# Edge stage of a graph-attention layer: sums in three parts, exponentials in two SBUF buffers, running maxima by a scan

**Trace summary.** The page is one execution under the profiler, slowest core; times in us unless marked ns, Lnnn a source line. Parts: engine busy times, 40 slices in busy tenths (PEclk is TensorE's granted clock), DMA queues, the critical chain, the costliest instruction groups (busy, mean ns, idle before and its releaser), DMA issues.

```text
span 2329.2 us, 42823 instructions
## 1 busy us (share of the span) xinstructions
PE 1770.3 (76%) x12098; PEld 1545.2 (66%) x12098; DVE 1762.0 (76%) x5422; ACT 1553.7 (67%) x3225; POOL 1181.6 (51%) x1167
## 2 busy tenths in 40 slices
PE   6526666666666666666665899999399999999998
PEld 5414444444444455444544788889399999999998
DVE  7359999999999999999999688887455555555554
ACT  3366766677666677666773678787376666666665
POOL 3377777777777777777760134444222222222223
PEclk9757777777777777777777899999699999999999
DMA  7767777777777667766763223322735346435432
GB/s 233 196 183 213 214 213 205 200 208 210 213 222 200 194 200 210 224 196 200 201 189 123 66 80 107 98 86 70 252 47 121 48 115 155 88 48 155 84 48 37
DMA packets 276607, 358.07 MB, mean 154 GB/s; under 512 B 118918, under 2 KB 208863, under 8 KB 271635
## 3 DMA queue, kind: packets, MB, share of 16 engines
q1 hardware_dynamic: 211954, 202.64, 27.9%
q0 software_dynamic: 63840, 151.61, 27.7%
q10 hardware_dynamic: 576, 1.09, 0.2%
HBM read 464.93 MB, written 95.79 MB: 241 GB/s over the span
## 4 chain that ended last, share of the span: by engine, by line
PE 44%; DVE 33%; issue 12%; POOL 3%; DVEq 3%; ACT 3%; DMA 2%; SPq 0%; ACTq 0%; POOLq 0%
PE bank L1147 12%; PE bank L1148 12%; PE bank L1149 12%; DVE edge_mem L1018 5%; PE bank L950 4%; DVE win_mem L1044 4%; DVE edge_sum L1063 2%; POOL edge_mem L764 2%; DVE win_mem L1040 2%; DVE win_mem L982 2%; DVEq L979 2%; DVE old L979 2%; DVE piece_lo L1143 2%; DVE seg_max L1055 1%; DVE layer_rounded L1143 1%
## 5 line engine op out<-in xcount | busy, mean ns | idle before, releaser
L764 POOL DMA_INDIRECT edge_mem<-node_table,src_col x880 | 838.3, 953 | 288.7 <-issue 252.8
L950 PE MATMUL bank<-edge_mem 128*128 128x264 f32 x1760 | 528.3, 458 | 10.1 <-DVE win_mem L1044 5.1
L1147 PE MATMUL bank<-expert_rounded 128*128 128x256 f32 x1792 | 508.5, 284 | 27.9 <-DVE expert_rounded L1143 27.9
L1148 PE MATMUL bank<-expert_rounded 128*128 128x256 f32 x1792 | 508.2, 284 | 0.0
L1149 PE MATMUL bank<-expert_rounded 128*128 128x256 f32 x1792 | 508.2, 284 | 0.0
L950 PEld LDWEIGHTS bank<-edge_mem 128*128 128x128 f32 x1760 | 379.3, 225 | 124.0 <-issue 45.1
L1882 POOL DMA_INDIRECT out<-expert_mem,slot_tok x112 | 174.1, 1555 | 499.2 <-DVE expert_mem L1819 479.2
L1147 PEld LDWEIGHTS bank<-expert_rounded 128*128 128x128 f32 x1792 | 345.2, 193 | 28.2 <-issue 25.7
L1143 DVE TENSOR_TENSOR expert_rounded<-expert_mem,expert_rounded 128x512 fp32r<-128x512 f32 x280 | 193.9, 693 | 215.7 <-ACT expert_rounded L1869 142.5
L1869 ACT ACTIVATE expert_mem<-bank,par 128x256 f32<-128x256 f32 x448 | 224.1, 500 | 196.5 <-PE bank L1149 196.5
L1148 PEld LDWEIGHTS bank<-expert_rounded 128*128 128x128 f32 x1792 | 345.2, 193 | 0.0
(11 more groups left out here) (236 smaller groups left out, 3772.1 us busy)
## 6 DMA issues: line engine op xcount, KB each, us to landing
expert_rounded<-split_w SPq DMA_DIRECT2D x228, 1024.0 KB
edge_mem<-step_place SPq DMA_DIRECT2D x55, 512.0 KB, 7.3
split_w<-piece_hi SPq DMA_DIRECT2D x72, 256.0 KB
split_w<-piece_lo SPq DMA_DIRECT2D x72, 256.0 KB
piece_full<-in_L_ffn_W SPq DMA_DIRECT2D x64, 256.0 KB, 5.5
expert_mem<-expert_rows SPq DMA_DIRECT2D x224, 64.0 KB, 2.7
edge_mem<-node_table,src_col POOLq DMA_INDIRECT x880
node_table<-win_mem SPq DMA_DIRECT2D x12, 544.0 KB, 4.9
```

Of the source, the lines that this page charges most:

```text
L764: pool.indirect_dma_start(gath[g % NGB][:, t, :], None, node_table, bass.IndirectOffsetOnAxis(ap=src_col[:, k, t % 2:t % 2 + 1], axis=0)). ...
L950: ins = pe.matmul(bank[4 + at % 3][:, 0:AGG], onehot[g % 2][:, 2 * k + j, :], gath[g % NGB][:, 2 * k + j, 0:AGG], start=(j == 0), stop=(j ...
L1147: pe.matmul(out_ap, s_hi, m_lo, start=start, stop=False)
L1148: pe.matmul(out_ap, s_lo, m_hi, start=False, stop=False)
```

**Starting point.**

- median of 3 runs: 2332.3 us
- profiled execution, its own time: 2330.47 us
- its span: 2329.2 us
- mean granted TensorE clock: 0.852
- busy: PE, VectorE, ScalarE, GpSimd: 76%, 76%, 67%, 51%
- first and last source-row gather start: 97.9, 1214.1 us
- last of the 440 additions to the window sums starts: 1278.0 us

**Reference program.**

```python
h = (xn @ W).reshape(N, HEADS, HEAD_DIM)            # 8 heads of 32
a_src = jnp.einsum('nhd,hd->nh', h, att_src)
a_dst = jnp.einsum('nhd,hd->nh', h, att_dst)
e = jax.nn.leaky_relu(a_src[src] + a_dst[dst], NEG_SLOPE)
emax = jax.ops.segment_max(e, dst, num_segments=N)
ee = jnp.exp(e - emax[dst])
denom = jax.ops.segment_sum(ee, dst, num_segments=N)
alpha = ee / denom[dst]
msg = h[src] * alpha[:, :, None]
agg = jax.ops.segment_sum(msg, dst, num_segments=N)
```

**Patch.**

- The node chain no longer walks through the 8 steps. ScalarE copies the old maxima of the 8 windows ahead of it and lays out the markers that tell where a step begins a new window; VectorE makes the running maxima of the group with one scan over 8 heads of 9 entries. The markers of all steps are made once, in the node stage.
- The exponentials of a group lie in one of two SBUF buffers instead of in one PSUM bank, and are computed in place. The exponential no longer waits for the weighting and the additions of the group before.
- TensorE sums steps 0 and 1 of a group in that group's own pass, steps 2 to 4 at the head of the next, and steps 5 to 7 behind the next group's edge values. VectorE adds steps 0 to 4 between the parts of the node chain, then makes the scores, and puts steps 5, 6 and 7 between segment maxima, candidates and weighted rows.
- ScalarE's widening of the one-hot matrix, its rounding of weight pieces and the end of the transposed one-hot matrix change places.

```diff
...
         win_word = sb1("win_word", [1, NG], I32)
+        reset = sb1("reset", [P, NG, GS])
         g1 = sb1("g1", [P, 2, KC])
...
         assert PB0 + 1600 + 4 * NK * EB + 16 + NK * EB // 2 <= OT0 + 2 * GT * P - P
...
         newm = sb1("newm", [P, GS, HEADS])
+        found, running = sb1("found", [P, HEADS, GS + 1]), sb1("running", [P, HEADS, GS + 1])
+        topm, reset_wide = sb1("topm", [P, GS, HEADS]), sb1("reset_wide", [P, HEADS, GS + 1])
         nodeval = sb1("nodeval", [P, GS, 2 * HEADS])
...
         edge_sum = sb1("edge_sum", [P, GT, 2 * HEADS])
-        max_sum = sb1("max_sum", [P, GS, HEADS + 1])
         rest = sb1("rest", [P, GS, 2 * HEADS])
-        shift0 = sb1("shift0", [P, GS, HEADS])
+        max_sum = rest[:, :, 0:HEADS + 1]
+        shift0 = topm
         absent = sb1("absent", [P, GS])
-        exponent = sb1("exponent", [P, GT + GS, HEADS])
-        score, scale_arg = exponent[:, 0:GT, :], exponent[:, GT:GT + GS, :]
+        exponent = [sb1(f"exponent{i}", [P, GT + GS, HEADS]) for i in range(2)]
+        wgt, scale = [e[:, 0:GT, :] for e in exponent], [e[:, GT:GT + GS, :] for e in exponent]
         piece_full = [sb1(f"piece_full{i}", [P, PIECE]) for i in range(2)]
...
...
+                pe.wait_ge(resets_made, 1)
+                pe.matmul(bank[7][:, 0:NSTEP], ones[0:1, :], reset_row[0:1, :], start=True, stop=True).then_inc(resets_spread, 1)
             if i in COLS:
...
                 dve.wait_ge(win_spread, 1)
+                step(dve.tensor_copy(win_f[:, :], bank[7][0:1, 0:NSTEP]))
                 t = step(dve.tensor_copy(win_row[:, :], bank[7][0:1, 0:NSTEP]))
                 dve.wait_ge(dve_step, t)
+                t = step(dve.tensor_tensor(reset_row[:, 1:NSTEP], win_f[:, 1:NSTEP], win_f[:, 0:NSTEP - 1], ALU.not_equal))
+                dve.wait_ge(dve_step, t)
+                t = step(dve.tensor_scalar(reset_row[:, 1:NSTEP], reset_row[:, 1:NSTEP], -BIG, None, ALU.mult))
+                dve.wait_ge(dve_step, t)
+                dve.memset(reset_row[:, 0:1], -BIG).then_inc(resets_made, 1)
                 t = step(dve.tensor_tensor(win_delta[:, :, 1:GS], wr[:, :, 1:GS], wr[:, :, 0:1].to_broadcast([1, NG, GS - 1]), ALU.subtract))
...
                     dve.wait_ge(dve_step, t)
+            if i == 12:
+                dve.wait_ge(resets_spread, 1)
+                dve.tensor_copy(reset[:, :, :].rearrange("p g k -> p (g k)"), bank[7][:, 0:NSTEP]).then_inc(resets_kept, 1)
             if i == 6:
...
 
-        b_exp = bank[2][:, 0:(GT + GS) * HEADS].rearrange("p (t h) -> p t h", h=HEADS)
-        wgt, scale = b_exp[:, 0:GT, :], b_exp[:, GT:GT + GS, :]
         b_res = bank[3][:, 0:D]
         assert NT < NG
+        EARLY, MIDST = 2, 5
         n_small = 1 + KC + 3 + 3 * E
...
         def edges_act():
+            words = {}
+
+            def window(g, k):
...
+
+            def read_old(g):
+                if g >= 1:
+                    act.wait_ge(scale_taken, g)
+                act.copy(reset_wide[:, :, 1:GS + 1], reset[:, g, :].unsqueeze(1).to_broadcast([P, HEADS, GS]))
+                for k in range(GS):
+                    ins = act.copy(old[:, k, :], win[:, window(g, k), AGG:WROW])
+                ins.then_inc(old_read, 1)
+
+            act.wait_ge(h_kept, NT)
+            act.wait_ge(resets_kept, 1)
             act.wait_ge(cols_copied, 2 * 3)
...
                 n = g + 1
+                if 0 <= g < NG:
+                    act.wait_ge(oh_ready, g + 1)
+                    if g >= 2:
+                        act.wait_ge(summed, GS * (g - 2) + GS)
+                    act.copy(onehot[g % 2], onehot16[g % 2]).then_inc(oh_wide, 1)
                 if n < NG:
...
                     act.activation(o16, o16, ACT.Relu, scale=-1.0, bias=ones[:, 0:1]).then_inc(oh_ready, 1)
+                    read_old(n)
                     oht = onehot_t[n % 2].rearrange("p t n -> p (t n)")
...
                     act.activation(oht, oht, ACT.Abs, scale=-1.0, bias=iota_col[:, 0:1]).then_inc(oht_step, 1)
-                    for i in pieces_of(n):
-                        high_piece(i)
-                    act.wait_ge(oht_step, n + 1)
-                    act.activation(oht, oht, ACT.Relu, scale=-1.0, bias=ones[:, 0:1]).then_inc(oht_ready, 1)
                 if 0 <= g - 1 < NT:
...
                 if n < NG:
-                    values = b_cand[:, EB:EB + P].rearrange("p (j k h) -> p j k h", j=2, k=GS)
                     if n >= 1:
...
                              last_col[:, n * GS:(n + 1) * GS, :].rearrange("p k j -> p j k").unsqueeze(3))
-                    act.wait_ge(cand_turned, n + 1)
-                    act.copy(cand[:, :, :, 0, 0:HEADS], values).then_inc(cand_high, 1)
                 if 0 <= g < NG:
...
                     act.wait_ge(scored, g + 1)
-                    if g >= 1:
-                        act.wait_ge(weighted, NM * g)
-                        act.wait_ge(added, GS * g)
-                    act.activation(b_exp, exponent[:, :, :], ACT.Exp).then_inc(weights_ready, 1)
+                    act.activation(exponent[g % 2][:, :, :], exponent[g % 2][:, :, :], ACT.Exp).then_inc(weights_ready, 1)
                 if n < NG:
+                    values = b_cand[:, EB:EB + P].rearrange("p (j k h) -> p j k h", j=2, k=GS)
+                    act.wait_ge(cand_turned, n + 1)
+                    act.copy(cand[:, :, :, 0, 0:HEADS], values).then_inc(cand_high, 1)
+                    for i in pieces_of(n):
+                        high_piece(i)
                     act.wait_ge(cand_left, n + 1)
                     act.copy(cand[:, :, :, 1, 0:HEADS], cand_rest[:, :, :, :]).then_inc(cand_middle, 1)
-                if 0 <= g < NG:
-                    act.wait_ge(oh_ready, g + 1)
-                    if g >= 2:
-                        act.wait_ge(summed, GS * (g - 2) + GS)
-                    act.copy(onehot[g % 2], onehot16[g % 2]).then_inc(oh_wide, 1)
+                    act.wait_ge(oht_step, n + 1)
+                    act.activation(oht, oht, ACT.Relu, scale=-1.0, bias=ones[:, 0:1]).then_inc(oht_ready, 1)
 
...
                 if g >= 1:
-                    for k in range(GS):
+                    for k in range(EARLY, MIDST):
                         sum_step(g - 1, k)
-                        if k == 1 and g - 1 < NT:
-                            residual_product(g - 1)
-                if n < NG:
-                    pe.wait_ge(asrc_ready, n + 1)
-                    if n >= 1:
-                        pe.wait_ge(cand_left, n)
-                    for j in range(2):
-                        ins = pe.transpose(b_asrc[0:HEADS * GS, j * P:(j + 1) * P], asrc[:, j, :, :].rearrange("p k h -> p (k h)"), ident[:, :])
-                    ins.then_inc(asrc_turned, 1)
+                    if g - 1 < NT:
+                        residual_product(g - 1)
                 if 0 <= g < NG:
...
                 if n < NG:
+                    pe.wait_ge(asrc_ready, n + 1)
+                    if n >= 1:
+                        pe.wait_ge(cand_left, n)
+                    for j in range(2):
+                        ins = pe.transpose(b_asrc[0:HEADS * GS, j * P:(j + 1) * P], asrc[:, j, :, :].rearrange("p k h -> p (k h)"), ident[:, :])
+                    ins.then_inc(asrc_turned, 1)
+                if g >= 1:
+                    for k in range(MIDST, GS):
+                        sum_step(g - 1, k)
+                if n < NG:
                     pe.wait_ge(masked, n + 1)
...
                     ins.then_inc(cand_turned, 1)
+                if 0 <= g < NG:
+                    for k in range(EARLY):
+                        sum_step(g, k)
                 if n < NG:
...
                 dve.wait_ge(dve_step, t)
-                t = step(dve.tensor_tensor(newm[:, :, :], ms[:, :, 0:HEADS], absent[:, :].unsqueeze(2).to_broadcast([P, GS, HEADS]), ALU.add))
-                dve.wait_ge(dve_step, t)
-                for k in range(GS):
-                    w = window(g, k)
-                    if k:
-                        dve.wait_ge(dve_step, t)
-                    t = step(dve.tensor_copy(old[:, k, :], win[:, w, AGG:WROW]))
-                    yield
-                    dve.wait_ge(dve_step, t)
-                    t = step(dve.tensor_tensor(win[:, w, AGG:ROW], win[:, w, AGG:ROW], newm[:, k, :], ALU.max))
-                    yield
+                if g >= 1:
+                    step(dve.tensor_copy(found[:, :, 0:1], running[:, :, GS:GS + 1]))
+                t = step(dve.tensor_tensor(found[:, :, 1:GS + 1].rearrange("p h k -> p k h"), ms[:, :, 0:HEADS],
+                                           absent[:, :].unsqueeze(2).to_broadcast([P, GS, HEADS]), ALU.add))
+                yield
+                dve.wait_ge(dve_step, t)
+                dve.wait_ge(old_read, g + 1)
+                t = step(dve.tensor_tensor_scan(running[:, :, :].rearrange("p h k -> p (h k)"), reset_wide[:, :, :].rearrange("p h k -> p (h k)"),
```

(144 more changed lines are left out.)

**Outcome.** The edit cost 4.2% of the run time.

The changed kernel takes 2431.6 us, the median of 8 runs (2428.95 to 2433.8), against 2333.3 us before; the ratio is 1.042, 95% interval 1.0408 to 1.0430. It is 98 us slower. The profiled execution has a span of 2428.8 us, 99.6 us more.

What follows compares the result with a forecast made beforehand. GpSimd's gathers and VectorE together were taken to bound the edge stage. Gather waits -12, tail -14 and markers +3 summed to -23 us, giving 2309 us, range 2291 to 2337 us.

Steps and rivals of the forecast that it cites:

- GpSimd's gathers as the bound of the edge stage: Edge stage: GpSimd issues gathers back to back, 16 taking 20.02 us a group, and bounds the stage together with VectorE.
- The later stages: Stages after the edge stage: should keep their times and only start earlier.
- Waits of gathers on the sums: Edge stage, GpSimd: up to 15 us of gather waits (1116 - 1101) could be had; 12 us counted in the sum.
- The tail behind the last gather: End of edge stage: from last gather to last addition, 64 us before, estimated at some 50 us, 14 us less.
- The markers: Node stage: making the markers there costs about 3 us.
- The gathers are untouched: Edge stage, GpSimd: gathers keep the stage at 20.02 us a group, so most of 55 x 1 us cannot be had.
- the forecast 1.5 us saved: VectorE, edge stage: 2.97 us a group of copies and maxima removed, 1.1 us of small operations added, net about 1.5 us.
- The rival named: ScalarE, edge stage: nine small copies and 4 us of waits make 20.4 us a group, 2354 us; slower had chance 0.14.

**Why the prediction was wrong.**

The forecast was 2309 us, faster; the measured 2431.6 us, 98 us slower than before, lie far outside 2291 to 2337. The main cause: the exponentials, moved from PSUM to SBUF, made VectorE's multiplies hold up GpSimd's gathers, which took 124.3 us more in all (838.3 to 962.6 us).

**What held.** It named GpSimd's gathers as the bound of the edge stage, beside VectorE, and the runs confirm it: before the change 880 gathers of 0.946 us and 0.305 us of issue fill 1101 of 1116 us, and afterwards the last gather starts 116.5 us later while the span grows by 99.6 us. The later stages kept their time, as forecast (1051.3 us behind the last addition, 1051.2 before). Of the smaller terms:

- Waits of gathers on the sums, forecast at 12 us of at most 15: the 25.2 us that the forecast read as waits hold 14.3 us of issue (47 x 0.305), so some 11 us of waiting were there, and all of it went (17 stretches left, 5.2 us). Nor was 15 the most to be had: at their mean of 0.953 us the gathers and their issue filled 1107 of the 1116 us. It gained nothing, because the gathers grew by far more.
- The tail behind the last gather, forecast at 50 us, held: the last addition starts 46.9 us after it (1377.5 less 1330.6), against 63.9 before.
- The markers, forecast at 3 us, held: the first gather starts 4.2 us later (102.1 against 97.9).

**The step that failed.** "The gathers are untouched": the forecast kept them at 0.946 us each and counted the move of the exponentials from PSUM to SBUF as costing nothing. No instruction of GpSimd was changed, and VectorE's multiplies took as long as before (0.42 to 0.43 and 1.25 us), but those of the rows and of the window sums now read both inputs from SBUF. A gather that starts under such an instruction does not finish until that instruction has ended, and sometimes the next ones as well. The mean gather went from 953 to 1094 ns, which is 124 us over 880 gathers, on the engine that had no slack. From 300 to 900 us, 196 gathers that started under no instruction with two SBUF inputs were 0.5 us too long in all; 90 that started under a weight multiply were 50.4 us too long. The trace before had the sign: the gather line's longest was 1406 ns beside a median of 946, and its eight longest gathers all started under a rounding of a weight piece, which read both inputs from SBUF in that kernel too.

**The cause is shown by runs.** With the weights and five of eight scales put back in PSUM, and the new order, the scan and ScalarE's copies left as they are, the kernel took 2313.9 us. So the location of the exponentials costs 118 us in the new order, and the rest of the change is worth 0.8% (ratio 0.992, 0.9904 to 0.9937). With the weights alone put back it took 2326.5 us. In the kernel before, the move to SBUF alone cost 25 us, in a single run (2359.2 us). With the exponentials in SBUF but every wide multiply cut into four, the changed kernel took 2360.5 us, although VectorE had more work.

**The rest of the sum.** The run with most exponentials in PSUM shows what the forecast for the remainder was worth: 2313.9 against 2309 us. VectorE's busy time there is 18.0 us a group (177.8 us for 158 gathers, 16 to a group) against 19.0 before, so the forecast 1.5 us saved were 1.0. The stage still went by the gathers: 158 of them in 200 us, with 160 before. In that run the gathers themselves took 848.3 us, 10 us more than before, and this ate the idle time saved before them (9.3 us): from the first gather to the last it took 1115.1 us, with 1116.2 before. So the term of 12 us for the gathers' waits gave 1 us even there. The gain came from the tail, 46.0 us instead of 63.9, a little more than forecast, and that 2313.9 lies near 2309 is in part luck.

**The rival named.** The forecast saw the danger in ScalarE, which gets nine copies, and priced it at 2354 us (its own terms give 2357: 2332.3 + 22 + 3). It was not there: in the changed kernel ScalarE is busy 137.6 of 200 us and waits 48.2 of them for gathered rows. The eight copies of old maxima run in a string of 0.94 us. ScalarE's busy time per group grew from 14.1 to 15.5 us in the run with most exponentials in PSUM.

**Why the same move cost 25 us in the old order and 118 us in the new one.** The traces show most of it. A held gather ends 0.82 us after the instruction that held it, and 0.305 us later the next one starts, 1.12 us after that instruction's end. What counts is what VectorE runs at that moment. In the old order the second wide multiply began 0.12 us after the end of the first, so the next gather started 1.00 us into it, with 0.25 us left, and was held 0.12 us (28 of 29 passes from 300 to 900 us, 3.3 us in all). In the new order additions stand between them, the second began 0.93 us after the first's end, and the next gather started 0.20 us into it and was held 0.92 us (25 of 27 passes; with the other two, 24.2 us). That explains 21 of the 32 us by which the gathers' excess in this stretch differs between the two kernels (32.6 and 64.9 us, from unrounded lengths). The idea that the additions bring the multiplies into step with the gathers is thus right, but putting the three multiplies side by side was no cure: the kernel took 2445.2 us, because there the next gather started 0.04 us into the third multiply and was held 1.09 us, in 20 of 26 passes. In the old order less waiting and a shorter tail took up 23 us of the gathers' 54.3 (10.8 and 12.6 us).

**What stays open.** No run moved the second multiply in the new order to a moment at which the next gather misses it, so that this alone would give the time back is not shown. Nor was it settled when a held gather gets in between two such instructions and when it waits for the whole string.

A version with two PSUM buffers for all exponentials was not tried.

**To carry to other kernels.**

Before moving an operand of VectorE from PSUM to SBUF, look at whether GpSimd issues gathers at that time and has slack; the cost stands in neither engine's instruction count, and shows as a higher maximum and mean of the gather line with a nearly unchanged median (948 ns, 946 before). If a gather-bound stage must have such operands in SBUF, short instructions hold the gathers for less: four of 264 elements instead of one of 1056 gave 66 of 98 us back. Where such instructions follow each other, look at what runs when the gather behind a held one starts: here that decided between 0.12 and 0.92 us. A bound found by multiplying a count by a duration holds only if the change leaves alone what the instructions run beside.

**What was new about the hardware.**

- A gather of 0.945 us took 1.31 to 1.87 us when it started under a VectorE instruction with two SBUF inputs, and 3.59 us under three of them without a gap. Its excess is close to the time that the instruction still ran after the gather's start, less 0.13 us: 1.05 - 0.13 = 0.92 us for the one of 1.87 us. In the kernel before with its exponentials in SBUF this holds within 0.015 us for 262 of the 263 gathers that started at least 0.05 us into such an instruction and 0.16 us or more before its end, and in the changed kernel within 0.07 us for 234 of 236. A gather that started within 0.045 us of the instruction's start was sometimes not held at all (0.94 us).
- VectorE did not pay: its 1056-element multiply took 1.25 us with its second input in PSUM or in SBUF, beside gathers in both cases.
- The cost is not proportional to the amount of such work. The same multiplies cost 25 us in one order of the program and 118 in another, and a third order, with the three wide ones side by side, was another 18 us slower (116 us above the kernel before, where the changed kernel was 98).
